# Two transformer blocks in one kernel: norm arithmetic joined for both token tiles, QKV bias as a 65th weight row, rotation read from PSUM

### What is the reference?

```python
def layer_norm(x, g, b):
    m = jnp.mean(x, axis=-1, keepdims=True)
    v = jnp.var(x, axis=-1, keepdims=True)
    return (x - m) * jax.lax.rsqrt(v + LN_EPS) * g + b
...
qkv = x.reshape(B, N, C) @ w_qkv.T + b_qkv
...
# apply_rot_embed_cat, layer 0 alone
return jnp.concatenate([x1 * cos - x2 * sin, x2 * cos + x1 * sin], axis=-1)
...
attn = jax.nn.softmax(jnp.einsum('bhqd,bhkd->bhqk', q * hd ** (-0.5), k), axis=-1)
...
x = shortcut + gamma_1 * h
shortcut = x
h = layer_norm(x, ln2_g, ln2_b)
h = jax.nn.gelu(h @ w_fc1.T + b_fc1, approximate=False) @ w_fc2.T + b_fc2
return shortcut + gamma_2 * h
...
# layer 1
attn = (attn.reshape(Bw, NH, WS, WS, WS, WS) + rel_h[..., :, None] + rel_w[..., None, :]).reshape(Bw, NH, N, N)
```

### What does the change do?

Each norm adds epsilon once and takes one inverse root, both for the two token tiles together. The bias of queries and keys becomes row 65 of the second QKV weight tile, met by a row of ones in the transposed tokens, so the bias tiles, their broadcast loads and the additions go. In layer 0, VectorE computes both sine products and the cosine product straight from PSUM, and GpSimd's share goes; in layer 1 the high and low parts are read from PSUM. Several orders change too: the constants are loaded from ScalarE's queue, the loads behind x on SyncE's queue wait for x, the load of `KT` is issued last on GpSimd's queue, GpSimd splits the relative position table and writes the padding table before it splits the layer 1 MLP weights, and VectorE writes the low part of the padding table after the second norm of layer 0. Six products of ones are added in layer 0.

```diff
-WARM = {"load": (10, 0), "qkv": (0, 1), "stack": (8, 0), "second": (0, 0), "scores": (0, 6), 
+WARM = {"load": (14, 0), "qkv": (2, 1), "stack": (8, 0), "second": (0, 0), "scores": (0, 6), 
         "rel": (0, 0), "first": (0, 0), "maxima": (2, 1), "rows": (1, 1), "next_maxima": (0, 0), "first_exp": (0, 0),
...
         pad_limit, pad_score, key_scale = (consts[:, AT["pad"].start + k:AT["pad"].start + k + 1] for k in range(3))
-        WQ0, WQ1 = each("WQ0", [P, 3 * C]), each("WQ1", [C1, 3 * C])
-        b_qkv = each("b_qkv", [P, 3 * C])
+        WQ0, WQ1 = each("WQ0", [P, 3 * C]), each("WQ1", [C1 + 1, 3 * C])
         WP = each("WP", [P, 2, C])
...
         ones = sb("ones", [P, P])
-        half = sb("half", [P, 1])
+        half = sb("half", [P, 2])
         spare = sb("spare", [1, 4])
...
         XL = each("XL", [P, NT], dt=F32R)
-        QK = each("QK", [P, 2, 2 * C])
         QS, KS = sb("QS", [P, 2, NH, ST], F32R), sb("KS", [P, 2, NH, ST], F32R)
...
-        loads = ("x", "consts", "wq0", "wq1", "bq0", "bq1", "wp0", "wp1", "wf0", "wf1", "w20", "w21", "bias0", "bias1",
+        loads = ("x", "consts", "wq0", "wq1", "wp0", "wp1", "wf0", "wf1", "w20", "w21", "bias0", "bias1",
                  "ones", "hot", "rw", "pad", "rh", "wh1")
...
         xh_act, xh_dve, xl_done = sem("xh_act"), sem("xh_dve"), sem("xl_done")
-        qk_mm, qk_done, v_mm, v_done = sem("qk_mm"), sem("qk_done"), sem("v_mm"), sem("v_done")
+        qk_mm, ones_row, v_mm, v_done = sem("qk_mm"), sem("ones_row"), sem("v_mm"), sem("v_done")
         cos_done, sin_done, rope_done = sem("cos_done"), sem("sin_done"), sem("rope_done")
...
+        def queries_keys(l, t, keys):
+
+            return heads((bank[QK_BANK[t]] if l else QKR[:, t, :])[:, C * keys:C * keys + C])
+
         def rel_parts(ap):
...
             load("x", X0[:], d["x"])
-            load("consts", consts[:], d["consts"])
+            sp.wait_ge(in_["x"], 16)
             load("ones", ONEf[:], d["one"])
...
                     load("wq1", WQ0[l][:], d["wqkv1"][0:P])
-                    load("wq1", WQ1[l][:], d["wqkv1"][P:C])
-                    load("bq1", b_qkv[l][:], d["bqkv1"].broadcast_to([P, 3 * C]))
+                    load("wq1", WQ1[l][:], d["wqkv1"][P:C + 1])
                     load("rw", RWf[:], d["rw"])
...
                     v.bn_aggr(mv[k][:, t, :], stats[k][:, t, :]).then_inc(n_aggr, 1)
-                for t in range(2):
-                    dve.wait_ge(n_aggr, 2 * k + t + 1)
-                    v.tensor_scalar(veps[k][:, t:t + 1], mv[k][:, t, 1:2], EPS[k // 2], None, ALU.add).then_inc(n_veps, 1)
-                for t in range(2):
-                    dve.wait_ge(n_rstd, 2 * k + t + 1)
+                dve.wait_ge(n_aggr, 2 * k + 2)
+                v.tensor_scalar(veps[k][:], mv[k][:, :, 1], EPS[k // 2], None, ALU.add).then_inc(n_veps, 1)
+                dve.wait_ge(n_rstd, k + 1)
+                for t in range(2):
                     v.tensor_scalar(xn[k][:, t, :], src[:, t, :], mv[k][:, t, 0:1], rstd[k][:, t:t + 1],
...
-            def queries_keys(l, t):
-                dve.wait_ge(qk_mm, 2 * l + t + 1)
-                if l == 0 and t == 0:
-                    dve.wait_ge(in_["bq0"], 16)
-                elif t == 0:
-                    dve.wait_ge(in_["bq1"], 16)
-                v.tensor_tensor(QK[l][:, t, :], bank[QK_BANK[t]][:, 0:2 * C], b_qkv[l][:, 0:2 * C], ALU.add)\
-                    .then_inc(qk_done, 1)
-
             def rotate(t):
-                dve.wait_ge(qk_done, t + 1)
-                v.tensor_tensor(heads(QKC[:, t, :]), heads(QK[0][:, t, :]),
-                                cos_t[:, t:t + 1, :].broadcast_to([P, 2 * NH, HD]), ALU.mult).then_inc(cos_done, 1)
-
-            def rotated(t):
+                n = HD // 2
+                dve.wait_ge(qk_mm, t + 1)
+                qk = heads(bank[QK_BANK[t]][:, 0:2 * C])
+                for k in range(2):
+                    v.tensor_tensor(heads(QKS[:, t, :])[:, :, n * k:n * k + n], qk[:, :, n - n * k:HD - n * k],
+                                    sin_t[:, t:t + 1, n * k:n * k + n].broadcast_to([P, 2 * NH, n]), ALU.mult)\
+                        .then_inc(sin_done, 1)
+                v.tensor_tensor(heads(QKC[:, t, :]), qk, cos_t[:, t:t + 1, :].broadcast_to([P, 2 * NH, HD]), ALU.mult)\
+                    .then_inc(cos_done, 1)
+                dve.wait_ge(sin_done, 2 * t + 2)
                 dve.wait_ge(cos_done, t + 1)
-                dve.wait_ge(sin_done, 2 * t + 2)
                 v.tensor_tensor(QKR[:, t, :], QKC[:, t, :], QKS[:, t, :], ALU.add).then_inc(rope_done, 1)
...
-                src = heads((QK[l] if l else QKR)[:, t, C * keys:C * keys + C])
-                dve.wait_ge(high[keys], 2 * l + t + 1)
+                src = queries_keys(l, t, keys)
+                dve.wait_ge(high[1 if l else keys], 2 * l + t + 1)
                 if keys:
...
             v.memset(half[:], -0.5)
+            for l in range(LAYERS):
+                last = v.memset(XG[2 * l][C1:C1 + 1, 1, :], 1.0)
+            last.then_inc(ones_row, 1)
             for l in range(LAYERS):
...
                         .then_inc(sine_signed, 1)
+                    dve.wait_ge(sine_signed, 1)
                 for t in range(2):
...
                     affine(l, 2 * l, 1, t, C1).then_inc(xg_dve, 1)
-                queries_keys(l, 0)
                 if l == 0:
                     rotate(0)
-                    queries_keys(l, 1)
-                    rotated(0)
                     rotate(1)
-                else:
-                    low_part(l, 0, 0)
-                    queries_keys(l, 1)
-                if l == 0:
-                    low_part(l, 0, 0)
-                    rotated(1)
+                low_part(l, 0, 0)
                 low_part(l, 0, 1)
...
                         padding_exp_sums()
-                if l == 0:
-                    padding_table_low()
                 normalise(l, 0)
...
                 split_tokens(l)
+                if l == 0:
+                    padding_table_low()
                 result(l)
...
-                src = heads((QK[l] if l else QKR)[:, t, C * keys:C * keys + C])
+                src = queries_keys(l, t, keys)
                 if keys == 0:
                     if l:
-                        act.wait_ge(qk_done, 2 * l + t + 1)
+                        act.wait_ge(qk_mm, 2 * l + t + 1)
                     else:
...
+            act.dma_start(consts[:], d["consts"]).then_inc(in_["consts"], 16)
             act.dma_start(WQ0[0][:], d["wqkv0"][0:P]).then_inc(in_["wq0"], 16)
-            act.dma_start(WQ1[0][:], d["wqkv0"][P:C]).then_inc(in_["wq0"], 16)
-            act.dma_start(b_qkv[0][:], d["bqkv0"].broadcast_to([P, 3 * C])).then_inc(in_["bq0"], 16)
+            act.dma_start(WQ1[0][:], d["wqkv0"][P:C + 1]).then_inc(in_["wq0"], 16)
             act.wait_ge(warm, 1)
...
             def inverse_deviation(k):
-                for t in range(2):
-                    pool.wait_ge(n_veps, 2 * k + t + 1)
-                    g_.tensor_tensor(rstd[k][:, t:t + 1], veps[k][:, t:t + 1], half[:], ALU.pow).then_inc(n_rstd, 1)
-
-            def sine_half(t):
-
-                pool.wait_ge(qk_done, t + 1)
-                n = HD // 2
-                for k in range(2):
-                    g_.tensor_tensor(heads(QKS[:, t, :])[:, :, n * k:n * k + n],
-                                     heads(QK[0][:, t, :])[:, :, n - n * k:HD - n * k],
-                                     sin_t[:, t:t + 1, n * k:n * k + n].broadcast_to([P, 2 * NH, n]), ALU.mult)\
-                        .then_inc(sin_done, 1)
+                pool.wait_ge(n_veps, k + 1)
+                g_.tensor_tensor(rstd[k][:], veps[k][:], half[:], ALU.pow).then_inc(n_rstd, 1)
...
-                pool.wait_ge(wf_split, LAYERS)
                 pool.wait_ge(in_["rw"], 16)
...
             pool.wait_ge(pads_set, 1)
-            g_.dma_start(KT[ST:P], d["hot"].unsqueeze(1).broadcast_to([P - ST, NH, NT])).then_inc(in_["hot"], 16)
             g_.dma_start(RW[0:ST, 0:2 * WS], d["rw"]).then_inc(in_["rh"], 16)
             g_.dma_start(WH[1][:], d["w11"]).then_inc(in_["wh1"], 16)
-            pool.wait_ge(sine_signed, 1)
-            sine_half(0)
-            sine_half(1)
+            g_.dma_start(KT[ST:P], d["hot"].unsqueeze(1).broadcast_to([P - ST, NH, NT])).then_inc(in_["hot"], 16)
+            pool.wait_ge(rope_done, 1)
             scale_projection()
...
             pool.wait_ge(down_scaled, 1)
+            split_tables()
             split_fc1(1)
-            split_tables()
             inverse_deviation(1)
...
                 mm(o, XG[2 * l][:, 0, tok], WQ0[l][:, cols], start=True, stop=False)
-                return mm(o, XG[2 * l][0:C1, 1, tok], WQ1[l][:, cols], start=False, stop=True)
+                return mm(o, XG[2 * l][0:C1 + 1, 1, tok], WQ1[l][:, cols], start=False, stop=True)
...
                 pe.wait_ge(in_[f"wq{l}"], 2 * 16)
+                pe.wait_ge(ones_row, 1)
```

(9 more changed lines are left out.)

### Where does the old version spend its time?

One profiled execution on the slowest core, in us unless ns is written; L12 is line 12 of the kernel. 1 busy time (PEld: TensorE's weight loads), 2 busy tenths in 40 slices (PEclk: granted clock), 3 DMA queues, 4 the chain that ended last, 5 costly groups with the idle time before them and its releaser, 6 DMA issues.

```text
span 128.7 us, 2035 instructions; the slowest of 8 cores (123.0 to 128.7 us)
## 1 busy us (share of the span) xinstructions
PE 112.1 (87%) x778; PEld 90.5 (70%) x778; DVE 63.6 (49%) x160; ACT 49.1 (38%) x103; POOL 43.1 (33%) x59
## 2 busy tenths in 40 slices
PE   6769999597996069978998999999999998997992
PEld 6633497475983029857995488988979975784991
DVE  5352399989600143473046489645387422557002
ACT  0070035424775005025362277530132866504530
POOL 8097499998039800060006000000022220123000
PEclk9999999999999955999999999755556999999999
DMA  3999999999610000000000000000000000000001
GB/s 96 222 104 132 265 317 274 278 262 291 257 78 0 0 8 0 0 0 0 5 0 0 3 0 0 5 0 0 0 0 5 3 0 0 0 5 0 0 0 61
DMA packets 3849, 8.59 MB, mean 67 GB/s; under 512 B 384, under 2 KB 2048, under 8 KB 3840
## 3 DMA queue, kind: packets, MB, share of 16 engines
q1 hardware_dynamic: 2464, 5.93, 17.6%
q0 software_dynamic: 1008, 1.80, 5.7%
q10 hardware_dynamic: 368, 0.74, 4.0%
HBM read 8.27 MB, written 0.20 MB: 66 GB/s over the span
## 4 chain that ended last, share of the span: by engine, by line
PE 51%; DMA 16%; SPq 11%; DVE 8%; POOL 6%; issue 4%; POOLq 0%; ACT 0%; DVEq 0%
DMA W<-in_w 16%; SPq L279 11%; PE bank L1031 6%; PE bank L1020 5%; PE bank L1038 5%; PE bank L916 4%; PE bank L873 3%; PE bank L871 3%; PE bank L818 3%; PE bank L946 3%; PE bank L1004 2%; PE bank L817 2%; PE bank L947 2%; PE bank L846 2%; PE bank L965 2%
## 5 line engine op out<-in xcount | busy, mean ns | idle before, releaser
L1038 PE MATMUL bank<-ones 128*128 128x128 f32 x158 | 27.3, 321 | 1.0 <-DVE ones L475 1.0
L1038 PEld LDWEIGHTS bank<-ones 128*128 128x128 f32 x158 | 24.3, 230 | 3.6 <-issue 2.5
L405 DVE TENSOR_REDUCE smax<-bank 128x2 f32<-128x392 f32 (+1 forms) x24 | 13.9, 620 | 3.8 <-PE bank L916 3.6
L600 ACT ACTIVATE PT<-bank 128x452 f32<-128x452 f32 x24 | 12.6, 548 | 6.5 <-PE bank L947 6.0
L668 POOL TENSOR_TENSOR rstd<-veps,half 128x1 f32<-128x1 f32 x8 | 4.3, 552 | 29.1 <-DVE veps L318 29.1
L947 PE MATMUL bank<-mT,ONE 128*128 128x196 f32 (+1 forms) x48 | 12.7, 285 | 0.0
L947 PEld LDWEIGHTS bank<-mT,ONE 128*128 128x128 f32 x48 | 9.6, 200 | 0.0
L545 ACT ACTIVATE XG<-bank,consts 128x128 f32<-128x128 f32 (+1 forms) x8 | 3.7, 456 | 15.1 <-PE bank L812 15.1
L1031 PE MATMUL bank<-W,GT 128*128 128x192 f32 x48 | 9.1, 325 | 0.0
L709 POOL TENSOR_TENSOR WL<-W,WH 128x768 fp32r<-128x768 f32 x4 | 7.2, 1820 | 5.6 <-DMA W<-in_w 5.5
L539 ACT ACTIVATE QT<-bank 64x512 fp32r<-64x512 f32 (+4 forms) x13 | 6.9, 555 | 5.6 <-PE bank L873 3.6
(11 more groups left out here) (123 smaller groups left out, 226.4 us busy)
## 6 DMA issues: line engine op xcount, KB each, us to landing
W<-in_w SPq DMA_DIRECT2D x2, 768.0 KB, 18.2
W<-in_w SPq DMA_DIRECT2D x2, 576.0 KB, 19.7
bias<-in_bias SPq DMA_DIRECT2D x2, 384.0 KB, 16.4
KT<-in_hot POOLq DMA_DIRECT2D x1, 768.0 KB, 21.1
WH<-in_w POOLq DMA_DIRECT2D x1, 768.0 KB, 23.8
WP<-in_wproj SPq DMA_DIRECT2D x2, 192.0 KB, 14.8
WQ<-in_wqkv ACTq DMA_DIRECT2D x1, 288.0 KB, 4.6
b_qkv<-in_bqkv ACTq DMA_DIRECT2D x1, 288.0 KB, 10.1
```

What stands on the lines that cost most here:

```text
L405: v.tensor_reduce(smax[t][l][:, i // 2, ODD * (i % 2):ODD * (i % 2) + 2], bank[S_BANKS[u % 3]][:, 0:2 * keys].rearrange("p (h k) -> p h k" ...
L600: a.activation(PT[:, h, :], bank[ST_BANKS[h % len(ST_BANKS)]][:, 0:SROW], ACT.Exp).then_inc(p_exp, 1)
L1038: mm(bank[k][:, 0:P], ones[:], ones[:], start=True, stop=True)
```

### How fast was the old version?

| | |
|---|---|
| median time, three runs (lowest, highest) | 130.85 us (129.89, 134.75) |
| time of the profiled execution | 130.86 us |
| its span on the slowest core; spans of all cores | 128.7 us; 123.0 to 128.7 us |
| TensorE busy | 112.1 us, 87% of the span |
| VectorE busy | 63.6 us, 49% |
| ScalarE busy | 49.1 us, 38% |
| GpSimd busy | 43.1 us, 33% |
| granted clock 39 to 43, 43 to 45, 45 to 51, 51 to 53 us | 1.00, 0.85, 0.50, 0.94 |
| granted clock 80 to 82, 82 to 98, 98 to 100 us | 0.99, 0.50, 0.74 |
| longest wait of VectorE from 26 to 46 us | 10.2 us, on GpSimd's padding table |
| longest wait of TensorE | 5.5 us, on VectorE's normalised output |
| longest wait of GpSimd from 26 to 46 us | 5.5 us, on the load of the layer 1 MLP weights |

### What happened to the run time?

New time over old: 0.914, so faster.

The kernel after takes 119.53 us (median of four runs, 118.54 to 120.48), against 131.43 us for the kernel before, run beside it. The ratio is 0.914, 95% interval 0.900 to 0.929. Its profiled execution took 119.89 us.

The account below looks back on a forecast made before the run. The prediction took TensorE to set the end almost everywhere, except where it stands still in layer 0 waiting on VectorE. Its terms, 5.4 + 2.5 + 3 + 0.8 - 2 = 9.7 us, gave 121.2 us, 80% range 116.5 to 126.

Parts of the forecast that it names:

- The pause: End of layer 0's attention: moving the padding table's low-part write behind the residual and reordering GpSimd takes out about 5.4 us.
- The clock after the pause: Layer 0, weighted sums to residual: 6.9 us against 4.4 in layer 1, another 2.5 us saved if the clock stays up.
- The start: Layer 0's start: warming products raise the clock sooner, rotation from PSUM drops an addition and a hop; 3 us, certainly over 1.
- Joint roots and the missing addition in layer 1: Norms and layer 1: joined inverse roots and the dropped bias addition save about 0.8 us together.
- The 2 us held against the sum: Loss of 2 us: denser TensorE throttled longer, later loads letting the MLP weight split hold up layer 0's second norm.
- the strongest rival: Layer 0: TensorE throttled to half, loads 3 us later, rotation gains nothing; about 134 us; slower by over 2% had 0.01.

### Why was the prediction right?

**The main cause.** Two parts of the change carry most of the gain, and undoing either costs about two thirds of it or more. The first is the place of the padding table. At the end of layer 0's attention VectorE waited for a padding table of layer 1, which stood behind the last weight load in GpSimd's queue; on the slowest core TensorE stood still for 5.46 us, and now for 0.04. The second is the bias row with the rotation from PSUM. It starts the scores earlier, partly because VectorE's rotation no longer runs beside GpSimd's weight scaling, and it drops the additions of layer 1. With only the padding table moved the kernel took 127.6 us (ratio to the kernel before on the same chip 0.983), with everything but that move 126.2 us (0.971), with everything but the bias row and the rotation from PSUM 127.7 us (0.978); with all of it 119.5 us (0.914), against 131.4 before.

The parts don't add up. With the table put back the wait's end was set by the load, so an earlier start only waited longer (4.1 to 6.8 us on all eight cores). In three of the four kernels without the bias row the slowest core was held by something else. These are the kernel with only the table moved, the one with all but the bias row and the rotation, and the one with the bias tile and VectorE's sine products. In their profiled executions the slowest core spent 10 to 11.6 us of layer 0's attention at a granted clock of 0.50, and its attention took 22.0 to 22.3 us; in all their executions the slowest core's mean granted clock was 0.838 to 0.891. In the kernel after no core had more than 3.4 us of this, the attention took 15.9 to 19.0 us, and the slowest core's mean clock was 0.911 to 0.914. So part of the second gain is a clock that stays up. That is seen, but what starts or spares these stretches is not shown.

**The pause, forecast at 5.4 us: right, in its place.** On the slowest core 5.46 us became 0.04. But as a term that can be had by itself it was wrong: the move alone gave 2 us (ratio 0.983), undone it cost 6.7. The prediction read one core; three of the eight had no pause to lose, with spans of 123.0 to 126.4 us, and in the kernel with the move alone five of eight had 7 to 10 us at 0.50 in the attention.

**The clock after the pause, forecast at 2.5 us: right in kind, 1.9 us measured.** From the weighted sums to the residual it takes 5.00 us instead of 6.93. With the pause put back, the granted clock fell to 0.50 again, and the stretch took 6.5 us on the median of the eight cores. The Trainium skill ("TensorE: Matmul & The Clock Gate", Part 1) says that the default state is throttled and that activity releases the throttle; the fall in the idle pause agrees with it.

**The start, forecast at 3 us: right in kind, mis-sized.** Scores begin 5.1 us earlier on the slowest core. The warming products bring the QKV products from 1.62 to 0.88 us on the cores that were slow, but taking them out moved the start of the scores on the median of the eight cores by only 1.0 us, and the time by 0.7 to 2.6 us depending on what it is compared with, which is not clear of the noise. The prediction did not see the larger part: GpSimd beside VectorE. With the bias tile and GpSimd's sine products back, scores began at 22.2 us on the median core; one wait that keeps GpSimd from its weights until the rotation is over brought them to 19.5, against 18.8 in the kernel after and 24.3 before. The time did not follow: with that one wait the kernel took 125.6 us, where it had been 127.7 us without it, and the intervals overlap. Of the 6.1 us that it stays behind the kernel after, 0.7 are the start and 2.0 the additions in layer 1; the slowest core's mean clock was 0.862 in most of its executions, against 0.911 to 0.914, and the rest is not resolved further. The bias load played no part beside the new order of the loads: with it put back, and awaited, the kernel took 120.3 us. What the new order alone is worth was not tried.

**Joint roots and the missing addition in layer 1, forecast to save 0.8 us together: half of it has the wrong sign.** Joining the epsilon additions and the roots costs 0.48 us ahead of layer 1's QKV products and 0.34 us at each second norm, because the first tile waits for both. The missing addition saves more than was thought: from the first QKV product to the first transpose of maxima of layer 1 it takes about 1.8 us less (23.1 to 23.5 us, against 24.3 to 25.4 before; with the bias tile put back, 25.1 to 25.3).

**The 2 us held against the sum, for a TensorE throttled longer and for late loads: not where they were expected, but nearly as much at the end of the slowest core.** TensorE's windows of the kernel after, core 7:

```profile
68.00:70.00 2.00, 2.00 (x35) 0.80 0.04 8
70.00:84.00 14.00, 14.00 (x104) 0.50 0.00 0
84.00:86.00 2.00, 2.00 (x11) 0.50 0.04 8
86.00:88.00 2.00, 2.00 (x18) 0.93 0.00 0
...
106.00:114.00 8.00, 7.94 (x45) 0.79 0.00 0
```

Up to 88 us that is 0.8 + 14 + 2 + 0.28 = 17.1 us at 0.50 (the share missing from 1.00, doubled), as much as on the slowest core of the kernel before. But the last row adds 3.4 us in the layer 1 MLP, where that core had none. From layer 1's residual to the end core 7 takes 17.2 us, against 15.3 on the slowest core before and 15.6 on the cores of the kernel after without this stretch. Two of eight cores have one there in either kernel, so it is not shown that the change brings it. The lowest mean clock of a core was 0.911 in the profiled execution after and 0.838 before. The loads caused no new wait: GpSimd finished the last split at 36.86 us and idled until 43.76.

So the strongest rival, a TensorE throttled through layer 0 and no gain from the rotation (134 us), failed on both counts in the kernel after, though the throttled attention is real: it was seen in the kernels that had only part of the change. The forecast of 121.2 us came close to the 119.5 measured in part by luck, because its errors partly cancelled. On the slowest cores the start gained 2 us more than forecast, and the missing addition 1.5 us, where 0.8 us had been forecast for it and the norm together. Against that, the attention of layer 0 took 0.9 us longer, the clock after the pause gave 0.6 us less than forecast, the joint norm cost 0.8 us up to layer 1's QKV products, and the short stretch at 0.50 cost about 1.6 us by the difference between the cores.

### What carries over to other kernels?

Where one engine waits for a piece of preparation in another's queue, ask when that piece is first needed, and put it behind everything that can use the time; then look at every core, since the next one may be held by something else. Where two things hold up one path, a part measured alone may look nearly worthless: here the moved table gave 2 us alone and cost 6.7 us when it was undone. Keep an engine that prepares data in SBUF off the stretch in which VectorE is on the critical path, and join two small operations only if nobody waits for the first. When a stretch is mended and the time does not follow, as with the start at 19.5 us and 125.6 us in all, compare the granted clock of the slowest core before looking for more waits.

### What did the runs show of the hardware?

VectorE operations stretched to several times their length while GpSimd worked on SBUF: an addition of 128x384 took 3.29 us beside GpSimd's scaling of weights, and 0.86 us on a core whose GpSimd still waited for a load. Another case, timeline of the kernel after:

```profile
24.76 2.64 POOL L703 TENSOR_TENSOR W<-W,bias 128x1152 f32<-128x1152 f32 x1
25.22 2.20 DVE L408 TENSOR_SCALAR pmax<-smax,consts 128x4 fp32r<-128x4 f32 x1
...
29.82 0.50 DVE L408 TENSOR_SCALAR pmax<-smax,consts 128x4 fp32r<-128x4 f32 x1
```

An operation on four columns took 2.20 us and ended at 27.42, with GpSimd's at 27.40; the next of its kind took 0.50 us. The Trainium skill ("GPSIMD Engine Reference", Key points) says that GpSimd shares its SBUF interfaces with VectorE and contends with VectorE instructions that have two SBUF inputs or use a 2-port mode. These rows agree for the addition, which has two SBUF inputs; whether the operation on four columns used such a mode they don't show.

TensorE was granted 0.50 from 70 to 86 us while it was busy all the time, in the kernel before likewise from 82 to 98. By the rule quoted above, that activity releases the throttle, the clock would have stayed up here; the rows differ, and the measurement decides. What starts that stretch is not shown here, nor why some cores have one in layer 0's attention (26 to 36 us on core 2 of the kernel before, 22 to 32 us on one core of the kernel with the bias tile and VectorE's sine products).

GpSimd's power took 0.55 us for one column and 0.70 to 0.73 for two.
